# Distance weights: fixed offsets into a zero-padded row in place of shifted copies

## What was changed

TensorE reads the 32 columns of weights straight from `hot`, at an offset that depends on the half step; for that the loop over `J` in groups 1 to 6 is written out, so that the offset is a constant. `window`, its copies and its semaphore go; GpSimd counts the two writes of `hot` with `hot_ready`, for which TensorE waits once, before the first group. GpSimd's other work (roots, residual, copies of x, the opening's last part) stays, in the same order.

```diff
-        window = sb("window", [P, 2, NH, 32])
...
-            def windows(G, J, halves=(0, 1)):
-                for half in halves:
-
-                    pool.wait_ge(half_free, G * NHALF + J * 2 + (half + 1))
-                    nc.gpsimd.tensor_copy(window[:, half, :, :],
-                                          hot[:, :, bass.ds(J * -4 + (30 - 2 * half), 32)]).then_inc(win_ready, 1)
...
-            step(nc.gpsimd.tensor_copy(hot[0:C, :, 30], abs_wk[0:C, :]))
-            step(nc.gpsimd.tensor_copy(hot[C:P, :, 31], abs_wk[C:P, :]))
-            windows(0, 0)
-            pool.wait_ge(win_ready, 2)
+            nc.gpsimd.tensor_copy(hot[0:C, :, 30], abs_wk[0:C, :]).then_inc(hot_ready, 1)
+            nc.gpsimd.tensor_copy(hot[C:P, :, 31], abs_wk[C:P, :]).then_inc(hot_ready, 1)
...
-            for k in range(2, NHALF):
-                windows(0, k // 2, (k % 2,))
-                if k == 9:
-                    root(1, 2)
-                if k in (12, 14):
-                    residual((k - 12) // 2)
+            root(1, 2)
+            for part in range(2):
+                residual(part)
...
                 copy_x(G + 1, last)
-
-
-                for half in range(2):
-                    nc.gpsimd.tensor_copy(window[:, half, :, :],
-                                          hot[:, :, 30 - 2 * half:62 - 2 * half]).then_inc(win_ready, 1)
+                pool.wait_ge(x_copied, G + 2)
                 split_opening(G + 1)
...
             with pool.Fori(1, NG - 2) as G:
-                with pool.Fori(1, STEPS) as J:
-                    windows(G, J)
                 between(G)
-            with pool.Fori(1, STEPS) as J:
-                windows(NG - 2, J)
...
-            for k in range(2, NHALF):
-                windows(NG - 1, k // 2, (k % 2,))
-                if k == 9:
-                    root(0, 3)
-            root(1, 3)
+            for n in range(2):
+                root(n, 3)
...
-                    pe.wait_ge(win_ready, G * NHALF + J * 2 + (half + 1))
                     pe.wait_ge(dve_half, G * NHALF + J * 2 + (half + 1))
                     pe.wait_ge(act_half, G * NHALF + J * 2 + (half + 1))
+                    at = 30 - 2 * (2 * J + half)
                     for hd in range(NH):
                         for g in range(TQ):
-                            ins = nc.tensor.matmul(R[32 * g:32 * g + 32, hd, :], window[:, half, hd, :],
+                            ins = nc.tensor.matmul(R[32 * g:32 * g + 32, hd, :], hot[:, hd, at:at + 32],
...
+            pe.wait_ge(hot_ready, 2)
...
             with pe.Fori(1, NG - 1) as G:
-                with pe.Fori(0, STEPS) as J:
+                for J in range(STEPS):
                     distances(G, J)
                 attention(G, False)
```

More of the change, by code:

```diff
@@ L218, in build @@
         bv_ready = sem("bv_ready")
-        win_ready = sem("win_ready")
+        hot_ready = sem("hot_ready")
         dve_half, act_half = sem("dve_half"), sem("act_half")
@@ L294, in split_opening @@
             def split_opening(G):
-                pool.wait_ge(win_ready, G * NHALF + 2)
                 pool.wait_ge(rest_ready, G + 1)
```

## What the kernel has to compute

```python
def _l1_scores(q, k):
    scale = 1.0 / np.sqrt(q.shape[-1]).astype(np.float32)
    q_sbhw = q.transpose(1, 0, 2, 3)
    def one_query(qs):
        return -jnp.sum(jnp.abs(qs[:, None, :, :] - k), axis=-1) * scale
    s = jax.lax.map(one_query, q_sbhw)
    return s.transpose(1, 0, 2, 3)
...
v = (x @ wqv_w.T + wqv_b).reshape(b, t, 3 * h, d)
q, vf, vb = (v[:, :, :h], v[:, :, h:2 * h], v[:, :, 2 * h:])
k = x[:, :, None, :] * wk[None, None]
a = _l1_scores(q, k)                       # 16 x 128 x 128 tokens, 8 heads, 64 features
a = jnp.concatenate([a, jnp.zeros((b, 1, t, h), a.dtype)], axis=1)
a = jax.nn.softmax(a, axis=1)[:, :t]
```

## Where the time went without the edit

| | before |
|---|---|
| time, median of 3 runs | 714.06 us (710.60 to 715.25) |
| span of the profiled execution, its own time | 713.4 us |
| TensorE matmuls busy | 655.8 us (92%) |
| TensorE weight loads busy | 425.1 us (60%) |
| VectorE busy | 585.6 us (82%) |
| ScalarE busy | 520.0 us (73%) |
| GpSimd busy | 106.0 us (15%), of which 56.1 us the 114 window copies in rows of line 305 |
| TensorE's granted clock | nine tenths or more of full speed in 37 of 40 slices |

### Profiler output for the unedited kernel

One profiled execution on the slowest core, in us unless ns is written; L12 is line 12 of the kernel. 1 busy time (PEld: TensorE's weight loads), 2 busy tenths in 40 slices (PEclk: granted clock), 3 DMA queues, 4 the chain that ended last, 5 costly groups with the idle time before them and its releaser, 6 DMA issues.

```text
span 713.4 us, 23098 instructions
## 1 busy us (share of the span) xinstructions
PE 655.8 (92%) x9502; PEld 425.1 (60%) x9502; DVE 585.6 (82%) x931; ACT 520.0 (73%) x746; POOL 106.0 (15%) x172
## 2 busy tenths in 40 slices
PE   5698889999999999999999999999999999899997
PEld 5455555666566665666566656665666656554654
DVE  5899985899689979899699969996999699996342
ACT  4277753888678868888688858886788678876542
POOL 3322530111021101110101011100201021210000
PEclk9689998999999999999999999999999999999999
DMA  6000000000000000000000000000000000000001
GB/s 252 1 2 2 2 1 1 2 0 0 0 1 0 0 0 0 0 0 0 0 0 0 0 0 0 0 0 0 0 0 0 0 1 2 2 2 2 1 0 31
DMA packets 3407, 5.45 MB, mean 8 GB/s; under 512 B 2224, under 2 KB 2608, under 8 KB 3248
## 3 DMA queue, kind: packets, MB, share of 16 engines
q1 hardware_dynamic: 2944, 3.42, 1.4%
q10 hardware_dynamic: 432, 1.59, 0.6%
HBM read 4.49 MB, written 0.52 MB: 7 GB/s over the span
## 4 chain that ended last, share of the span: by engine, by line
PE 49%; DVE 32%; ACT 8%; issue 7%; DVEq 2%; DMA 1%; POOL 1%; ACTq 0%; SPq 0%; POOLq 0%
PE ps L1013 34%; DVE D L386 25%; ACT A L463 5%; PE ps L1063 3%; DVE A L721 2%; DVEq L386 2%; PE ps L1132 2%; ACT D L385 2%; PE ps L1143 1%; PE ps L1120 1%; DVE V L726 1%; DMA xc<-x_t 1%; PE ps L955 1%; PE ps L1003 1%; PE ps L989 1%
## 5 line engine op out<-in xcount | busy, mean ns | idle before, releaser
L1013 PE MATMUL ps<-D,window 128*32 128x256 f32 x8192 | 461.2, 382 | 35.4 <-DVE D L386 23.3
L386 DVE TENSOR_SCALAR D<-qn,neg_x 128x1024 f32<-128x1024 f32 x640 | 453.1, 779 | 32.3 <-PE ps L1013 31.9
L385 ACT ACTIVATE D<-qn,neg_x 128x1024 f32<-128x1024 f32 x384 | 412.6, 1145 | 69.6 <-PE ps L1013 60.7
L1013 PEld LDWEIGHTS ps<-D,window 128*32 128x32 f32 x8192 | 300.2, 110 | 193.2 <-issue 74.8
L305 POOL COPY window<-hot 128x256 f32 (+1 forms) x114 | 56.1, 492 | 396.5 <-PE ps L1013 396.4
L463 ACT ACTIVATE A<-ps,neg_xw 128x128 f32<-128x128 f32 x128 | 44.9, 402 | 31.2 <-PE ps L1013 31.2
L686 DVE TENSOR_SCALAR qn<-ps,const,inv_wk 128x256 f32<-128x256 f32 x64 | 29.8, 538 | 31.5 <-PE ps L989 31.5
L1036 PE MATMUL ps<-const,x_now 64*128 64x512 f32 x64 | 36.0, 642 | 0.0
L463 ACT ACTIVATION_READ_ACCUMULATOR A<-ps,neg_xw 128x1 f32 x128 | 31.0, 242 | 0.0
L469 ACT ACTIVATE V<-ps 128x1024 f32<-128x1024 f32 x8 | 8.3, 1038 | 25.7 <-PE ps L1036 25.7
L809 DVE TENSOR_TENSOR D<-D,ps 128x512 f32<-128x512 f32 x12 | 8.2, 687 | 21.8 <-ACT D L546 21.8
(11 more groups left out here) (150 smaller groups left out, 359.8 us busy)
## 6 DMA issues: line engine op xcount, KB each, us to landing
const<-cols SPq DMA_DIRECT2D x1, 1708.5 KB, 12.2
const<-cols ACTq DMA_DIRECT2D x1, 640.0 KB, 7.1
xc<-x_t SPq DMA_DIRECT2D x1, 520.0 KB, 8.9
row<-rows ACTq DMA_DIRECT2D x1, 512.0 KB, 8.3
out<-D SPq DMA_DIRECT2D x2, 256.0 KB, 2.6
row<-rows ACTq DMA_DIRECT2D x1, 405.0 KB, 4.8
xc<-x_t SPq DMA_DIRECT2D x2, 130.0 KB, 7.3
xc<-x_t SPq DMA_DIRECT2D x1, 260.0 KB, 8.4
```

The lines of the kernel that those rows point to most:

```text
L385: return nc.scalar.activation(dst, qn[:, :, b, :], ACT.Relu, bias=minus_x)
L386: return nc.vector.tensor_scalar(dst, qn[:, :, b, :], minus_x, 0.0, ALU.add, ALU.max)
L1013: ins = nc.tensor.matmul(R[32 * g:32 * g + 32, hd, :], window[:, half, hd, :], D[:, half, g, hd * GC:(hd + 1) * GC], start=False, stop=Fal ...
```

## On the chip

Run time went up by 1.7%.

The changed kernel takes 725.53 us (median of 4, 725.26 to 726.73) against 713.8 us of the kernel before in the same comparison: a ratio of 1.0174, with a 95% interval of 1.0142 to 1.0205. It is slower, by 1.7%.

What follows compares the result with a forecast made beforehand. TensorE and VectorE were taken to share the limit of the 7.56 us step in groups 1 to 6. From 714 us, minus 3 for late windows, plus 7.5 for five jumps: about 718.5 us, range 709 to 727 us.

Steps and rivals of the forecast that it cites:

- the fetch at each jump: At the five jumps back of the loop over groups, the first instruction packet may have to come first: 1 to 3 us each.
- The body of about nine packets: TensorE's written-out body of the loop over groups was estimated to grow from 30 KB to 150 KB, two packets to nine.
- the stall falls on the path: A group's first matmuls had run on without idle time, so a fetch stall at a jump adds to the time, 1.5 us each.
- 7.5 us for all the jumps, 1.5 us for each: Cost added for instruction fetches at the five jumps back between groups: 1.5 us taken for each, 7.5 us in all.
- the likeliest case, within 1%: Whole kernel: a time within 1% of the kernel before, given 0.53; slower by over 1% was given 0.37.
- removing them leaves the step as it is: Groups 1 to 6: window copies end about 3 us before TensorE needs them, so the 7.56 us step gains nothing.
- The 3 us for late windows: Groups 0 and 7: TensorE waited 1.9 and 1.8 us for windows; 3 us of these 3.7 us counted as gained.
- the reads to run ahead of TensorE inside a round: Inside one round of the loop over groups, instruction reads should run ahead; cost was counted only at the jumps back.

## Afterwards

### Why the prediction was right in direction and too small in size

**The main cause, shown.** TensorE's written-out loop body is too long to be kept, so at each of the five jumps back of the loop over groups its instructions have to be fetched again before the next group can begin. With the loop over groups written out as well, and nothing else altered, the kernel takes 706.15 us in place of 725.53, and the profiled span falls by 19.6 us. With the steps written out alone, the copies and their waits left as they were, the kernel takes 727.86 us where the kernel before takes 714.75. With four steps written out instead of eight there is no idle time at a jump and 26 packets of instructions are read in place of 85. The Trainium skill's page "Runtime: NRT & Kernel Launch", section "Instruction fetch mechanics", says that a taken branch whose target isn't in the current window of two pages forces a fetch before execution goes on. The traces agree on the stop, with 2.02 to 2.33 us per jump; on the window they differ, as the body of four steps, about five packets of 16.5 KB (0.43 MB in 26), was read only once.

**The prediction foresaw the fetch at each jump and took 1.5 us for it, within bounds of 1 to 3.** The idle time is 11.0 us over five jumps, 2.2 us each. That is inside the bounds, above the value taken. The body of about nine packets came out as estimated. That the stall falls on the path held as well: VectorE and ScalarE run out of pieces soon after TensorE's start (0.73 us and less at the first jump) and wait for it, and the five groups entered by a jump took 14.1 us longer together, about the 19.4 us of stops and slow matmuls less 5.6 us for their 35 shorter steps.

**The step that failed: 7.5 us for all the jumps, 1.5 us for each.** The term left out what follows the stop. After the idle time TensorE's granted clock is at 1.2 GHz, 0.60 and 0.55 of full speed in the next two stretches of 2 us, and the first 128 matmul records take 8.80 us in place of 7.11, each of the five times: 8.4 us more. The term of 7.5 us measured 11.0 + 8.4 = 19.4 us, and the likeliest case, within 1%, missed for that reason: without the 8.4 us the time would have been about 717 us, an estimate. How much of this comes is not fixed: with the steps written out alone, stops of 1.92 to 2.08 us were followed by losses of 0.2 to 1.7 us.

**A second step that failed: of GpSimd's window copies, "removing them leaves the step as it is".** TensorE's idle time in the steady step does not end on a copy, as was said. But a copy runs beside VectorE's first piece of the half, which takes 0.88 us with it and 0.75 us without, and this piece is on the path of every step. Steps went from 7.56 to 7.40 us; over 42 steps of groups 1 to 6 that is 6.7 us gained. With the copies kept and TensorE not waiting for them, the step is 7.52 us: so 0.12 us of it is the copy, and 0.04 us goes with TensorE's missing wait. That the time stayed below the 727 us at which the range ended was luck in this respect: without this gain, which the prediction had at nothing, it would have been about 732 us, an estimate. The Trainium skill's page "SBUF — State Buffer", section "Who interferes with whom", says that VectorE and GpSimd share one pair of ports under an exclusive lock, which, in VectorE's two-port modes, whoever issues first holds for its whole instruction; the traces agree that they disturb each other, but not that one is shut out for the whole of the other's instruction: the piece grew by 0.13 us where the copy beside it lasted 0.40.

**The 3 us for late windows were mostly not there.** In the first and the last group TensorE had waited 3.7 us, at four places, for a window that GpSimd's other work held up, and the prediction counted 3 us of that as gained. But the waits only changed their name: TensorE now waits there for VectorE's and ScalarE's pieces, 3.36 us in all, so 0.3 us are gained. TensorE's rows, timeline, of the kernel before and then of the one after, at the same four places:

```profile
63.96 3.66 PE L1013 MATMUL ps<-D,window 128*32 128x256 f32 x64 [1.13 <-POOL window L305]
...
102.28 3.66 PE L1013 MATMUL ps<-D,window 128*32 128x256 f32 x64 [0.79 <-POOL window L305]
...
609.82 3.66 PE L1013 MATMUL ps<-D,window 128*32 128x256 f32 x64 [1.13 <-POOL window L305]
...
634.34 3.66 PE L1013 MATMUL ps<-D,window 128*32 128x256 f32 x64 [0.62 <-POOL window L305]
```

```profile
62.20 3.66 PE L988 MATMUL ps<-D,hot 128*32 128x256 f32 x64 [0.98 <-DVE D L361]
...
101.80 3.66 PE L988 MATMUL ps<-D,hot 128*32 128x256 f32 x64 [0.78 <-ACT D L360]
...
620.51 3.66 PE L988 MATMUL ps<-D,hot 128*32 128x256 f32 x64 [0.98 <-DVE D L361]
...
644.90 3.66 PE L988 MATMUL ps<-D,hot 128*32 128x256 f32 x64 [0.62 <-ACT D L360]
```

From the last group's opening to the end the time fell by 0.55 us only. Group 0 ended 1.9 us earlier, but this can't be put down to the change: in the three other traces that keep GpSimd's program, or all of group 0, as before, its end varies by 4.4 us, and an earlier end goes with a higher granted clock of TensorE in two stretches:

| kernel | group 0 ends at | clock, 20 to 40 us | clock, 110 to 120 us |
|---|---|---|---|
| copies kept, nobody waiting | 130.15 us | 0.68 | 0.66 |
| before | 130.13 us | 0.59 | 0.66 |
| steps written out alone | 128.65 us | 0.74 | 0.66 |
| after | 128.23 us | 0.74 | 0.83 |
| four steps written out per round | 125.75 us | 0.74 | 1.00 |

What sets the clock there was not tried.

**The rest held.** The prediction expected the reads to run ahead of TensorE inside a round, and they did: no steady step shows an idle time for instructions.

The sum as measured, from the profiled span of 713.4 us: + 19.4 (five jumps) - 6.7 (42 steps) - 0.55 (last group) - 1.9 (up to the end of group 0, not separated from the spread) = 723.7, against a span of 723.9 us.

### What to carry to other kernels

Writing out an inner loop so that offsets become constants is not free when an outer hardware loop stays around it: count the instruction queue's packets per round, and either keep the body short (four steps here, 26 packets, no stop) or write out the outer loop too (75 packets, 706.15 us). Price a stop of TensorE by the stop and by the slow matmuls after it; here the second was up to 1.7 us on top of 2.2. A copy that nobody waits for can still lengthen the instruction that runs beside it: look at that neighbour's duration, not only at the waits. And a wait put down to one engine is gained only down to what would have ended it next: of 3.7 us of waits for a window 0.3 us were.

### What was not expected of the hardware

The granted clock fell for most of 4 us after stops of only 2.0 to 2.3 us, at five of five jumps in the changed kernel, but at only two of five in each of two other kernels that had these stops and kept the copies, after stops of 1.90 to 2.44 us; at the other six it stayed at 1.00, and the step after the stop lost 0.2 to 0.7 us, for a cause not found. What decides it was not found either. A jump back over about nine packets of instructions is followed by 11 packets read, as (85 - 30) / 5 shows, 30 being the estimate of the packets if the body were read once (23 + 7); over about five packets nothing is read again.
